# Sorting an MoE's tokens once by indirect DMA instead of gathering and scattering each tile by matmul

**Trace summary.** One profiled execution on the slowest core, in us unless ns is written; L12 is line 12 of the kernel. 1 busy time (PEld: TensorE's weight loads), 2 busy tenths in 40 slices (PEclk: granted clock), 3 DMA queues, 4 the chain that ended last, 5 costly groups with the idle time before them and its releaser, 6 DMA issues. The chain is left out here.

```text
span 1338.5 us, 17858 instructions
## 1 busy us (share of the span) xinstructions
PE 1180.6 (88%) x6018; PEld 750.0 (56%) x6018; DVE 1110.8 (83%) x1069; ACT 866.4 (65%) x1126; POOL 234.7 (18%) x111
## 2 busy tenths in 40 slices
PE   5699999999999999999999987396773698888885
PEld 3455556555565555655556532284533476666664
DVE  4488998898998899889899899827935789999997
ACT  3277787787777778778777774316711666666663
POOL 2000000000000000000000003326600534444444
PEclk9899999999999999999999999697775899999999
DMA  6844434434443443443443423266002967777771
GB/s 222 196 111 119 112 74 114 118 94 110 105 106 94 118 112 78 107 118 95 110 105 81 96 63 126 80 120 132 1 1 89 357 241 262 245 245 264 244 246 47
DMA packets 96198, 179.35 MB, mean 134 GB/s; under 512 B 12112, under 2 KB 12640, under 8 KB 96160
## 3 DMA queue, kind: packets, MB, share of 16 engines
q1 hardware_dynamic: 94192, 173.29, 45.0%
q0 software_dynamic: 1968, 5.58, 1.9%
HBM read 97.04 MB, written 2.10 MB: 74 GB/s over the span
## 5 line engine op out<-in xcount | busy, mean ns | idle before, releaser
L535 DVE TENSOR_TENSOR den_acc<-den_acc,probs 128x2048 f32<-128x2048 f32 x256 | 586.0, 2289 | 91.3 <-ACT probs L404 88.9
L404 ACT ACTIVATE probs<-psum 128x1024 f32<-128x1024 f32 x512 | 511.4, 1027 | 173.2 <-PE psum L301 157.8
L301 PE MATMUL psum<-wide,k_stack 128*128 128x512 f32 x1024 | 335.3, 410 | 17.5 <-DMA wide<-qh 10.7
L301 PEld LDWEIGHTS psum<-wide,k_stack 128*128 128x128 f32 x1024 | 181.9, 189 | 163.9 <-issue 106.5
L335 PE MATMUL psum<-probs,v 128*32 128x512 f32 x2048 | 246.2, 598 | 1.6 <-ACT probs L404 1.6
L1737 ACT CAST wsplit_h<-w 128x2048 fp32r<-128x2048 f32 x68 | 129.2, 1916 | 59.7 <-PE psum L1586 59.6
L1539 POOL TENSOR_TENSOR wsplit_l<-w,wsplit_h 128x2048 fp32r<-128x2048 f32 x26 | 133.1, 5120 | 142.0 <-ACT wsplit_h L1737 141.8
L847 POOL TENSOR_SCALAR mid<-o_acc 128x2048 f32<-128x2048 f32 x1 | 7.1, 7092 | 777.3 <-POOLq L174 777.3
L335 PEld LDWEIGHTS psum<-probs,v 128*32 128x32 f32 x2048 | 53.4, 109 | 123.4 <-issue 121.4
L1662 DVE TENSOR_TENSOR wsplit_l<-w,wsplit_h 128x2048 fp32r<-128x2048 f32 x42 | 103.4, 2462 | 1.4 <-ACT wsplit_h L1737 1.3
L284 PE MATMUL psum<-wv_h,ctx_h 128*128 128x512 f32 x192 | 76.9, 400 | 12.5 <-DVE wv_l L494 12.0
(11 more groups left out here) (212 smaller groups left out, 1591.9 us busy)
## 6 DMA issues: line engine op xcount, KB each, us to landing
w<-in_w SPq DMA_DIRECT2D x68, 1024.0 KB, 7.0
k_stack<-k_split SPq DMA_DIRECT2D x512, 128.0 KB, 2.7
ctx_raw<-in_ctxT SPq DMA_DIRECT2D x16, 768.0 KB, 4.5
b<-in_b POOLq DMA_DIRECT2D x9, 256.0 KB, 3.6
wide<-qh SPq DMA_DIRECT2D x8, 256.0 KB, 6.7
q_stack_s<-qh_s SPq DMA_DIRECT2D x8, 256.0 KB, 5.3
q_stack_s<-ql_s SPq DMA_DIRECT2D x8, 256.0 KB, 5.7
k_stack_s<-khl_s POOLq DMA_DIRECT2D x8, 256.0 KB, 10.4
```

The costliest lines, as they stand in the source:

```text
L301: last = pe.matmul(sbank(j), ks[:, g, j, c * P:c * P + P], qs[:, j, g, :], start=True, stop=True)
L404: act.activation(pr[i % CB][:, 2 * pair:2 * pair + 2, :], ps[:, pair * 1024:pair * 1024 + 1024], ACT.Exp).then_inc((ea_done, eb_done)[pair ...
L535: dve.tensor_tensor(dacc[:, g, :, :], dacc[:, g, :, :], pr[c][:, :, :], ALU.add).then_inc(den_dve, 1)
```

**Timings so far.**

| | us |
|---|---|
| median of 3 runs | 1340.38 |
| lowest and highest | 1334.54, 1341.51 |
| the profiled execution's own time | 1340.16 |
| its span | 1338.5 |
| busy PE / VectorE / ScalarE / GpSimd | 1180.6 / 1110.8 / 866.4 / 234.7 |
| mean granted TensorE clock | 0.947 of full |

**Computes.**

```python
x = x + cross_attention(layernorm(x), ctx)      # 16 heads, 8192 keys
x = x + self_attention(layernorm(x))            # 16 heads, causal, ALiBi
xf = layernorm(x)
scores = softmax(xf @ gate_w + gate_b)          # [512, 8]
topk_s, topk_i = top_k(scores, 2)
wf = sum_k(onehot(topk_i) * topk_s)             # weight of each expert, 0 if not chosen
out = zeros_like(xf)
for i in range(8):
    wi = wf[:, i:i + 1]
    y = relu(xf * wi @ w1[i] + b1[i]) @ w2[i] + b2[i]
    out = where(wi > 0, y, out)
return x + out
```

**Modification.** The two blocks of routing go into the self-attention's last block. Output projection, residual, layer norm, transposes and logits are done token tile by token tile. Top-2 comes from the vector engine's max and index instructions and the sums before each expert from a scan, in fewer steps. The table counts experts down from 7, and the loop's trip count is still its last entry, now less one. The weights of expert 7 are loaded while self-attention runs, into its freed space, and their first three low parts are made around the projection. Each token's scaled row, its residual and its number go by indirect DMA into a DRAM tensor sorted by expert, which was cleared at the start; each tile reads 128 rows of it (`xa`, `xb`), and stores its result by indirect DMA straight to the output. `perm`, `permT` and GpSimd's share of the low parts are gone. The biases enter as two-row matmuls from split copies in DRAM, the relu comes ahead of the transpose, and `hT_h` is now cast by ScalarE from PSUM. The diff, cut to its core (of the old loop's removed lines, only the heads of functions):

```diff
+                    sp.dma_start(f.rows_d, d["row0"].broadcast_to([TILES * P, ROW]).bitcast(F32))\
+                      .then_inc(f.rows_clear, 16)
...
+    def scalar_high(self, act, i):
+        act.copy(self.wh[i % HC][:, :, :], self.raw[i][:, :, :]).then_inc(self.wh_done, 1)
+    def vector_low(self, dve, i):
+        dve.tensor_tensor(self.wl[i % HC][:, :, :], self.raw[i][:, :, :], self.wh[i % HC][:, :, :].bitcast(F32),
+                          ALU.subtract).then_inc(self.wl_done, 1)
...
+                for i in range(HC):
+                    sp.dma_start(f.raw[i][:, :, :], f.chunk(d, slice(E - 1, E), i)).then_inc(f.w_in[i], 16)
+                sp.wait_ge(s_made, H * NT)
+                for i in range(HC, WC):
+                    sp.dma_start(f.raw[i][:, :, :], f.chunk(d, slice(E - 1, E), i)).then_inc(f.w_in[i], 16)
+                sp.wait_ge(o_made, G)
+                sp.dma_start(rc[:, :], d["route"]).then_inc(const_in, 16)
+                sp.dma_start(ids[:, :], d["ids"]).then_inc(ids_in, 16)
+                sp.wait_ge(y_made, NT)
...
+                pe.wait_ge(o_kept, G)
+                output(0)
+                output(1)
+                turn_x(0)
+                output(2)
+                pe.wait_ge(const_in, 16)
+                logits(0)
+                turn_x(1)
+                output(3)
+                logits_back(0)
+                logits(1)
+                turn_x(2)
+                logits_back(1)
+                logits(2)
+                turn_x(3)
...
+                def low(i):
+                    dve.wait_ge(f.wh_done, i + 1)
+                    f.vector_low(dve, i)
+                low(0)
                 keep_o(G - 1)
+                low(1)
+                low(2)
...
+                    dve.wait_ge(s.ln.std_done, 2 + t + 1)
+                    dve.reciprocal(rstd[:, t:t + 1], std[:, t:t + 1]).then_inc(s.ln.rstd_done, 1)
+                    dve.wait_ge(s.ln.rstd_done, 2 + t + 1)
+                    dve.tensor_scalar(xn3[:, t, :], x1, s.ln.mv[:, t, 0:1], rstd[:, t:t + 1],
+                                      ALU.subtract, ALU.mult).then_inc(s.ln.xn_done, 1)
...
+                then(dve.tensor_tensor_scan(cum[:, 1:E + 1], ones8, nt[:, :], 0.0, ALU.mult, ALU.add))
+                then(dve.scalar_tensor_tensor(base[:, :, :], cum[:, 0:E].unsqueeze(1).broadcast_to([P, NT, E]),
+                                              float(P), rank, ALU.mult, ALU.add))
+                then(dve.tensor_tensor(hit[:, :, :], base[:, :, :], oh[:, 0:NT, :].bitcast(F32), ALU.mult))
+                dve.tensor_reduce(pos[:, :], hit[:, :, :], AX.X, ALU.max).then_inc(pos_done, 1)
...
+                pool.wait_ge(pos_done, 1)
+                for t in range(NT):
+                    pool.wait_ge(xw_done, t + 1)
+                    pool.indirect_dma_start(f.rows_d[:, :], bass.IndirectOffsetOnAxis(pos[:, t:t + 1], 0),
+                                            xrow[:, t, :], None, bounds_check=TILES * P - 1)\
+                        .then_inc(f.rows_out, 16)
...
-                def _(pool):
-                    def low(n, i):
...
-                    def gather(it):
...
-                    def place(it):
...
+                sp.wait_ge(f.rows_out, 16 * NT)
+                sp.dma_start(xa[:, :], f.rows_d[0:P, 0:C]).then_inc(xa_in, 16)
+                with sp.Fori(0, last_tile(sp)) as n:
+                    e = sp.value_load(f.table[0:1, bass.ds(n + 1, 1)], min_val=0, max_val=E - 1)
+                    sp.wait_ge(xt_made, n + 1)
+                    load_a(n + 1)
                     for i in range(HC):
-                        load(following, i, 0)
-                    with sp.Fori(1, tiles(sp)) as it:
-                        e, following = expert(bass.ds(it, 1)), expert(bass.ds(it + 1, 1))
-                        for i in range(HC, WC):
-                            load(e, i, it - 1)
+                        sp.wait_ge(f.wl_done, n * WC + i + 1)
+                        sp.dma_start(f.raw[i][:, :, :], f.chunk(d, bass.ds(e, 1), i)).then_inc(f.w_in[i], 16)
+                    sp.wait_ge(stored, n + 1)
+                    load_b(n)
+                    for i in range(HC, WC):
+                        sp.wait_ge(f.wl_done, n * WC + i + 1)
+                        sp.dma_start(f.raw[i][:, :, :], f.chunk(d, bass.ds(e, 1), i)).then_inc(f.w_in[i], 16)
+                    sp.wait_ge(b2_used, n + 1)
+                    sp.dma_start(f.b1_row[:, :].bitcast(F32), f.b12_d[:, bass.ds(e * (HID + C), HID)]).then_inc(f.bias_in, 16)
...
+                def store(n):
+                    pool.wait_ge(y_done, n + 2)
+                    pool.sem_inc(store_begun, 1)
+                    pool.indirect_dma_start(out, bass.IndirectOffsetOnAxis(xb[:, C:C + 1].bitcast(I32), 0), y[:, :],
+                                            None, bounds_check=T - 1, oob_is_err=False).then_inc(out_done, 16)
+                    pool.wait_ge(out_done, n * 16 + 16)
+                    pool.sem_inc(stored, 1)
...
+                def three(out, xs, cols, i, q, last):
+                    pairs = ((f.wh[i % HC], xs[0]), (f.wl[i % HC], xs[0]), (f.wh[i % HC], xs[1]))
+                    for m, (w, a) in enumerate(pairs):
+                        mm = pe.matmul(out, a[:, cols, :], w[:, q, :], start=False, stop=(last and m == 2))
+                    return mm
...
+                def tile(n, more):
+                    first(n, 0)
+                    first(n, 1)
+                    turn_h(n, 0)
+                    first(n, 2)
+                    turn_h(n, 1)
+                    first(n, 3)
+                    turn_h(n, 2)
+                    second(n, 0)
+                    turn_h(n, 3)
+                    if more:
+                        turn_x(n + 1)
+                    for i in range(1, HC):
+                        second(n, i)
...
+                def h_low(n, i):
+                    part = slice(4 * i, 4 * i + 4)
+                    dve.wait_ge(hh_kept, n * HC + i + 1)
+                    dve.tensor_tensor(hT[1][:, part, :], bank(ps, 2 + i % 2).rearrange("p (q n) -> p q n", n=P),
+                                      hT[0][:, part, :].bitcast(F32), ALU.subtract).then_inc(hl_kept, 1)
+                def tile(n, more):
+                    for i in range(HC):
+                        low(n, HC + i)
+                        h_low(n, i)
+                    if more:
+                        x_low(n + 1)
+                        for i in range(HC - 1):
+                            low(n + 1, i)
+                    dve.wait_ge(w2_used, n * HC + HC)
+                    dve.wait_ge(xb_in, n * 16 + 16)
+                    dve.tensor_tensor(y[:, :], xb[:, 0:C], bank(ps, 4), ALU.add).then_inc(y_done, 1)
+                    if more:
+                        low(n + 1, HC - 1)
...
+                def relu(n, i):
+                    act.wait_ge(h_made, n * HC + i + 1)
+                    act.activation(hs[i % 2][:, :], bank(ps, i % 2), ACT.Relu).then_inc(h_kept, 1)
+                def h_high(n, i):
+                    act.wait_ge(ht_made, n * HC + i + 1)
+                    act.copy(hT[0][:, 4 * i:4 * i + 4, :], bank(ps, 2 + i % 2).rearrange("p (q n) -> p q n", n=P))\
+                       .then_inc(hh_kept, 1)
+                def tile(n, more):
+                    for i in range(HC):
+                        relu(n, i)
+                        if i:
+                            h_high(n, i - 1)
+                        high(n, HC + i)
+                    h_high(n, HC - 1)
+                    if more:
+                        x_high(n + 1)
```

More of the change, by code:

```diff
@@ L8 @@
 I32 = mybir.dt.int32
+U32 = mybir.dt.uint32
 ALU = mybir.AluOpType
@@ L26 @@
 U = G * CB
+DEN_MIN, DEN_MAX = 1e-6, 1e20
+E, HID = 8, 2048
+HC = HID // 512
+WC = 2 * HC
+TILES = T // P + E
+ROW = 2 * C + 1
+BW = E * (HID + C) // P
 def bank(ps, i, n=512):
@@ new lines, in late, with tiny @@
+        def late(name, shape, offset, dt=F32):
+            return nc.alloc_sbuf_tensor_at(name, shape, dt, offset=offset)
+        xrow = late("x_rows", [P, NT, ROW], sc_at)
+        xn3, xT3 = late("xn3", [P, NT, C], pT1_at), late("xnT3", [P, NT, NC, P], pT1_at + 4 * NT * C)
+        lgT = late("logitsT", [E, T], pT1_at + 8 * NT * C)
+        small_at = [v_at]
+        def tiny(name, shape, dt=F32):
+            at, n = small_at[0], 4
+            for k in shape[1:]:
+                n *= k
+            small_at[0] = (at + n + 31) // 32 * 32
+            return late(name, shape, at, dt)
@@ new lines, in self_attention @@
+        rc = tiny("route_const", [P, P + 2 * E + 4 * E + TILES + NC * E + 1])
+        cuts = [0]
+        for n in (P, E, 4 * E, TILES, NC * E, 1, E):
+            cuts.append(cuts[-1] + n)
+        tri, iotaR, thr, iotaT, gw, gb, ones8 = [rc[:, a:b] for a, b in zip(cuts, cuts[1:])]
+        mx8, ex, sh = [tiny(f"top_{n}", [P, NT, E]) for n in ("value", "exp", "shift")]
+        idx8 = tiny("top_index", [P, NT, E], U32)
```

(257 more changed lines are left out.)

510 lines of the change are left out of this document (99 added, 411 removed).

**Forecast.** The prediction took TensorE to bound the new loop, with DMA close. From 1340.4 us it took 70 for the tiles, 21 for the earlier first product and 3 more, giving about 1246 us, range 1229 to 1270.

**After the run.** The edit saved 3.6% of the run time.

The changed kernel took 1289.48 us (median of 4 runs, 1288.93 to 1291.42), the kernel before 1339.39 in the runs beside it; the ratio is 0.9635, with a 95% interval of 0.9606 to 0.9664. It is 50 us faster, where 94 were forecast, and outside the range.

The account below looks back on a forecast made before the run.

Parts of the forecast that it names:

- clearing the rows costs 0 to 3 us, since 48 us of block work hide it: Near the start: clearing the sorted rows moves 6.3 MB early, behind 48 us of block work, costing 0 to 3 us.
- The old loop was bound by VectorE, whose cast of `hT_h` is long because GpSimd works beside it: Old loop: VectorE, 100.8 us busy of 110, bounds it; its 128x512 cast takes 2488 ns because GpSimd works beside it.
- TensorE sets the tile, 26 us: New loop: 96 products at 0.24 us, five bias matmuls and 20 transposes take about 26 us a tile, DMA close at 24.
- The tiles give 70 us, the tail a little: Loop to the end: eight tiles take 208 us instead of about 279, 70 us off; the tail is a little shorter.
- about 279: Old loop: forecast's time in us for its eight tiles, at about 34 to 35 us each, less a tail of some 10.
- The first product comes 21 us earlier: Ahead of the loop: loads already there and shorter routing put the first product at about 1028 us, 21 us earlier.
- The way to the other side, 12 us a tile for indirect stores and serial reads: Loop: waits of 12 us times eight, and 30 ahead, would give about 1370 us; slower by over 0.5% had chance 0.02.

**Why the change gave half of what was forecast.**

**The main cause.** The change clears a 6.3 MB tensor in DRAM with one DMA near the start, ahead of the store of q in the same queue. That DMA took 36.6 us. The store behind it landed 37.9 us after its issue instead of 5.4, ScalarE waited 34.9 us for it instead of 2.3, and all compute engines stood still with it (none was busy from 80 to 100 us). With the clear moved into self-attention, and nothing else, the kernel took 1252.99 us instead of 1289.48. With the clear alone put into the old kernel, that one went from 1338.74 to 1370.97 us.

**The step that failed: clearing the rows costs 0 to 3 us, since 48 us of block work hide it.** It cost 36.5 us. Two things were wrong. One is the size: at the 384 GB/s of weight loads 6.3 MB would be 16 us, but this DMA, from DRAM to DRAM, moved them in 36.6 us, 172 GB/s. That alone would not have broken the step, since 36.6 is still less than 48. The other is what stands behind it. I had looked for the next block's data, wanted a block later. The store of q is wanted at once: ScalarE's fourth probabilities buffer lies over the tile that is stored, and the exponentials of the first block's fourth chunk wait for the store. That needed a look at addresses and waits in a function of which the diff changes one statement. With the two swapped in the queue, ScalarE waited 25.6 us for the third block's context, the next transfer behind the clear, and the kernel took 1281.98 us. So it is the place in the queue that costs, by what is wanted next; in self-attention the same transfer took 42.1 us and cost at most some 1 us. No run put the clear in a queue of its own, so it is not shown how much of the delay is the order within the queue, and how much the load on the DMA engines, which were 81 to 86% busy in the standstill.

The Trainium skill, page "DMA: Bandwidth & Descriptors", section "Queues, rings and completion order", says that on each DMA engine a queue's descriptors are taken in ring order. The store that landed 37.9 us after its issue, and 5.4 without the clear ahead, agrees.

**The old loop was bound by VectorE, whose cast of `hT_h` is long because GpSimd works beside it: right.** A tile fell from 34.0 us (the mean from the first `y` to the eighth) to 27.2. With GpSimd's three low parts of each tile cut to 16 elements a partition and all other instructions of the old loop kept, the tile was 28.7 us and the kernel took 1292.10 us, against 1336.42. So by this run 5.3 of the 6.8 us come from GpSimd leaving VectorE alone, and 1.5 is left for all else that differs in the new loop: gather, scatter and adds are gone, and VectorE makes all eight low parts. The old loop's cast of 128x512 took 0.42 us alone and, twice in each tile but the first, 4.8 us, until GpSimd's operation was over.

It isn't a trait of casts alone, as I came to think. Written as a maximum of two SBUF inputs, the operation waited up to 5.11 us too, and the kernel got slower, 1365.48 us against 1338.74. The Trainium skill, page "SBUF — State Buffer", section "Who interferes with whom", has both cases: copies and casts in a two-port mode, and operations with two SBUF inputs against a GpSimd operation that reads SBUF, wait for the whole of the other's instruction. The traces agree, with 4.85 and 5.11 us. They also agree that an operation with one input in PSUM does not wait: an add of 128x512 at 1190.53 us in the old trace took 0.62 us beside a GpSimd operation running from 1189.32 to 1193.94.

**TensorE sets the tile, 26 us: right cause, 1.2 us short.** It is busy in 40.00 of 40 us in the loop at full clock. 96 products at (8.17 / 36 =) 0.227 us are 21.8; the 20 transposes, five bias matmuls and changes between them take the other 5.4, where 3 were allowed (26 less 96 times 0.24). The DMA engines were 93 to 96% busy there, but no engine waited for a weight load.

**The tiles give 70 us, the tail a little: half luck.** From the first product to the end 65 us were saved, close to the forecast, but by two errors that cancel. The eight tiles gave some 54 us: the old tile was 34.0 us and not the 34.9 behind "about 279", and the new one 27.2 and not 26. The tail gave 10.7, where 3 at most were counted: from the last `y` to the end 15.5 us passed before and 4.8 after. The old loop made a first product and weight parts for a ninth tile that never came (68 casts of weight chunks, 64 now), and the store of the whole output was issued only at 1333.86 us. Without this luck the kernel with the clear moved would have come out further from the 1246 forecast than its 1252.99 us.

**The first product comes 21 us earlier: right.** From the end of self-attention (the last copy of `oT`) to it, the time fell from 66.1 to 43.3 us, so 22.7 earlier by that mark. With the clear moved it started at 1029.25 us, where 1028 was forecast. In the changed kernel itself it was late all the same, at 1063.82 us against 1049.51 before, by the loss in cross-attention. The four scatters and the read back took from 1048.90 to 1061.23 us, some 12 us where 10 were allowed.

**The way to the other side, 12 us a tile for indirect stores and serial reads, did not come.** TensorE waited for rows only once, 14.7 us ahead of the first tile; the stores overlap the next tile.

Of the 37.0 us lost up to the end of self-attention, 35.9 came back with the clear moved. The other 1.1 cannot be told from the spread: the same code of the old kernel came to that place at 983.45, 983.9 and 985.2 us in three traces.

**What to carry to other kernels.**

Before putting a long DMA into a queue, list what stands behind it and when each is wanted, stores too: a store is wanted as soon as another tensor over its tile is to be written. Put a transfer that nobody waits for where the queue has no successor for its whole length, and take its duration for the same kind (DRAM to DRAM, load) from a trace. When an operation's mean is far above its minimum, look at what ends at the same moment on another engine. Leaving that work out brought 44 us here, nearly as much as the whole rewrite. To do it on VectorE instead would add three subtractions of 2.29 us a tile to the 22.2 us that VectorE was busy in that run, 29 us in all, about TensorE's 28.7; this is an estimate and was not run.

**What the runs showed that was not expected.**

- A DRAM to DRAM DMA of 6.3 MB, rows of 4100 bytes from one repeated source row, took 36.0 to 42.1 us in four traces, 150 to 175 GB/s, where windows full of weight loads reached 384 GB/s.
- A VectorE operation with two SBUF inputs waited for GpSimd's (5.11 us instead of 0.69), and GpSimd's waits for VectorE's: 5.74 us at 1170.35, while VectorE was in one from 1169.33 to 1171.62, and 4.62 us at 1189.32, where none with two SBUF inputs was under way.
- One start 0.05 us behind GpSimd's instead of 0.20 us ahead of it cost a whole operation, 4.3 us. With the cast ahead of it replaced by an operation 0.27 us longer (0.69 instead of 0.42) this came in seven of eight tiles, and the kernel took 27 us more.
